# The load of the last two row biases, issued behind all other loads

## The edit

In SyncE's list the load of `rowb` moves from the eighth place to the last one before the output stores. The loads that stood behind it move up by one place. No other list changes.

```diff
     sp = [
-        ..., ('load', 'wf1_1'), ('load', 'wps'), ('load', 'rowb'),
-        ('load', 'wq2'), ('load', 'wv1'), ('load', 'wf1_0'), ('load', 'wf2_2'), ('load', 'wf1_3'), ('load', 'src1'), ('load', 'wf1_2'),
-        ('load', 'wv2'), ('load', 'wf2_1'), ('load', 'wk2'), ('load', 'rowa'), ('load', 'wpe'), ('load', 'wf2_3'), ('o3', 2), ('o3', 3),
+        ..., ('load', 'wf1_1'), ('load', 'wps'), ('load', 'wq2'),
+        ('load', 'wv1'), ('load', 'wf1_0'), ('load', 'wf2_2'), ('load', 'wf1_3'), ('load', 'src1'), ('load', 'wf1_2'), ('load', 'wv2'),
+        ('load', 'wf2_1'), ('load', 'wk2'), ('load', 'rowa'), ('load', 'wpe'), ('load', 'wf2_3'), ('load', 'rowb'), ('o3', 2), ('o3', 3),
     ]
```

More of the change, by code:

```diff
@@ L73, in program_steps @@
     sp = [
-        ('load', 'x'), ('load', 'wq1'), ('load', 'src0'), ('load', 'wk1'), ('load', 'wf2_0'), ('load', 'wf1_1'), ('load', 'wps'), ('load', 'rowb'),
-        ('load', 'wq2'), ('load', 'wv1'), ('load', 'wf1_0'), ('load', 'wf2_2'), ('load', 'wf1_3'), ('load', 'src1'), ('load', 'wf1_2'),
-        ('load', 'wv2'), ('load', 'wf2_1'), ('load', 'wk2'), ('load', 'rowa'), ('load', 'wpe'), ('load', 'wf2_3'), ('o3', 2), ('o3', 3),
+        ('load', 'x'), ('load', 'wq1'), ('load', 'src0'), ('load', 'wk1'), ('load', 'wf2_0'), ('load', 'wf1_1'), ('load', 'wps'), ('load', 'wq2'),
+        ('load', 'wv1'), ('load', 'wf1_0'), ('load', 'wf2_2'), ('load', 'wf1_3'), ('load', 'src1'), ('load', 'wf1_2'), ('load', 'wv2'),
+        ('load', 'wf2_1'), ('load', 'wk2'), ('load', 'rowa'), ('load', 'wpe'), ('load', 'wf2_3'), ('load', 'rowb'), ('o3', 2), ('o3', 3),
     ]
```

## The program it belongs to

```python
x = layernorm(tgt, ln1)                      # (16, 112, 256)
q, k, v = split(x @ sa_wqkv)                 # causal, padded self-attention
result = tgt + merge(softmax(mask(q k^T * C**-0.5)) v) @ sa_wproj + sa_bproj
xq, xs = layernorm(result, ln2), layernorm(src, ln2)     # src (16, 375, 256)
k2, v2 = split(xs @ ed_wkv); q2 = xq @ ed_wq             # cross-attention
result = result + merge(softmax(q2 k2^T * C**-0.5) v2) @ ed_wproj + ed_bproj
h = relu(layernorm(tgt, ln3) @ ff_w1 + ff_b1)            # 256 -> 1024
result = result + h @ ff_w2 + ff_b2
```

## Where the time went without the edit

| | |
|---|---|
| time, median of 3 runs | 80.48 us (80.29 to 82.85) |
| profiled execution, its own time | 80.37 us |
| span of its slowest core (core 3) | 78.8 us; the other cores 77.1 to 77.5 us |
| TensorE matmul busy | 71.7 us (91%) |
| VectorE busy | 48.1 us (61%) |
| ScalarE busy | 41.9 us (53%) |
| GpSimd busy | 10.0 us (13%) |
| input read | 5.55 MB |

### Profiler output for the unedited kernel

One profiled execution on the slowest core, in us unless ns is written; L12 is line 12 of the kernel. 1 busy time (PEld: TensorE's weight loads), 2 busy tenths in 40 slices (PEclk: granted clock), 3 DMA queues, 4 the chain that ended last, 5 costly groups with the idle time before them and its releaser, 6 DMA issues.

```text
span 78.8 us, 1935 instructions; the slowest of 8 cores (77.1 to 78.8 us)
## 1 busy us (share of the span) xinstructions
PE 71.7 (91%) x768; PEld 48.2 (61%) x768; DVE 48.1 (61%) x124; ACT 41.9 (53%) x69; POOL 10.0 (13%) x22
## 2 busy tenths in 40 slices
PE   2988897669999999999999999999999999999960
PEld 1354776558877586776473576384447877778620
DVE  3256783954959935537999798710979608103660
ACT  2401591663999943807735656564747855736000
POOL 4912000700036002000002000000021300000000
DMA  0898989999960000000000000000000000000003
GB/s 0 242 174 207 349 200 280 303 246 278 310 213 27 0 8 0 0 0 0 0 0 0 12 0 0 0 0 0 0 0 8 0 8 0 0 0 8 0 20 96
DMA packets 3260, 5.89 MB, mean 75 GB/s; under 512 B 394, under 2 KB 730, under 8 KB 3252
## 3 DMA queue, kind: packets, MB, share of 16 engines
q1 hardware_dynamic: 3252, 5.78, 27.1%
HBM read 5.55 MB, written 0.23 MB: 73 GB/s over the span
## 4 chain that ended last, share of the span: by engine, by line
PE 64%; DMA 13%; DVE 11%; SPq 6%; issue 2%; POOL 1%
PE misc L652 23%; DMA wv_sb<-wv 13%; PE xb L771 9%; PE pvb L822 6%; PE xb L791 6%; PE misc L843 5%; PE misc L854 5%; SPq L373 5%; DVE negm L580 3%; DVE xs L512 3%; PE xb L784 2%; PE misc L822 2%; PE misc L835 1%; DVE stats L497 1%; PE xb L750 1%
## 5 line engine op out<-in xcount | busy, mean ns | idle before, releaser
L485 ACT ACTIVATE prob<-xb 125x896 f32<-125x896 f32 (+1 forms) x16 | 13.8, 917 | 5.9 <-PE xb L791 5.5
L588 DVE TENSOR_REDUCE negm<-xb 112x2 f32<-112x750 f32 x8 | 7.5, 936 | 6.4 <-PE xb L771 6.4
L476 ACT ACTIVATE mcopy<-xb 112x750 f32<-112x750 f32 x8 | 6.4, 796 | 7.6 <-PE xb L771 7.6
L652 PE MATMUL misc<-xT,wf_sb 128*128 128x224 f32 x32 | 7.5, 361 | 0.0
L771 PE MATMUL xb<-k2t,q2z 32*112 32x375 f32 x64 | 7.2, 517 | 0.2
L611 DVE STREAM_TRANSPOSE ot<-pvb 128x512 f32<-128x512 f32 (+1 forms) x4 | 2.6, 647 | 7.7 <-PE misc L822 4.9
L592 DVE TENSOR_REDUCE negm<-mcopy 112x2 f32<-112x750 f32 x8 | 7.2, 923 | 0.0
L400 POOL TENSOR_TENSOR rstd<-veps,mhalf 125x3 f32<-125x3 f32 (+2 forms) x5 | 3.5, 709 | 25.3 <-DVE veps L505 25.3
L652 PE MATMUL misc<-wv_sb,xsT 128*125 128x256 f32 x24 | 6.4, 391 | 0.0
L822 PE MATMUL pvb<-prob,v 125*17 125x112 f32 (+1 forms) x208 | 6.1, 260 | 0.0
L652 PE MATMUL misc<-xsT,wk_sb 128*128 128x375 f32 x16 | 6.0, 500 | 0.0
(11 more groups left out here) (99 smaller groups left out, 115.6 us busy)
## 6 DMA issues: line engine op xcount, KB each, us to landing
wf_sb<-wf SPq DMA_DIRECT2D x8, 256.0 KB, 11.1
xs<-src SPq DMA_DIRECT2D x2, 336.0 KB
wk_sb<-wk SPq DMA_DIRECT2D x2, 256.0 KB, 9.2
wv_sb<-wv SPq DMA_DIRECT2D x2, 256.0 KB, 11.0
wq1v_sb<-wq1v SPq DMA_DIRECT2D x1, 266.5 KB, 3.4
wps_sb<-wps SPq DMA_DIRECT2D x1, 256.0 KB, 8.0
wq_sb<-wq SPq DMA_DIRECT2D x1, 256.0 KB, 9.9
wpe_sb<-wpe SPq DMA_DIRECT2D x1, 256.0 KB, 11.1
```

The costliest lines, as they stand in the source:

```text
L476: act.held(A(mcopy[:, slot, :, :], xb[0:T, 2:4, 0:S], ACT.Copy), s_xf, upto(s_xf, (("max2", *s[1:]), 1))).then_inc(s_mc, 1)
L485: i = A(prob[0:n, slot_of(s, jp), :, :], xb[0:n, 2 * jp:2 * jp + 2, 0:MP * T], ACT.Exp, scale=SCALE)
L588: i = V.tensor_reduce(most, xb[0:T, 0:2, 0:S], axis=AX_X, op=ALU.max, negate=True)
L652: i = M(dst, lhs(k), rhs(k), start=(k == 0), stop=(k == n - 1))
```

## On the chip

Slower: a run takes 14.2% more time than it did.

| | before | after |
|---|---|---|
| time, median | 80.55 us | 91.67 us |
| range | 80.29 to 82.85 us (4 runs) | 91.55 to 92.81 us (4 runs) |
| ratio | | 1.142 (95% interval 1.131 to 1.154) |
| profiled execution, its own time | 80.37 us | 92.81 us |
| span, slowest core | 78.8 us (core 3) | 91.2 us (core 2) |

The kernel became 11.1 us slower. The profiled execution of the kernel after is the longest of its four; the other three took 91.55 to 91.73 us.

What follows compares the result with a forecast made beforehand. The prediction took the kernel, where the change acts, as bound by the in-order work of GpSimd, VectorE and TensorE. It summed 80.48 + 9.0 (wait) + 1.3 (colder TensorE) = 90.8 us, range 88.3 to 93.0.

Steps and rivals of the forecast that it cites:

- That the load lands when the traffic ends: In SyncE's queue: rowb, now behind all other loads, lands at 25.0 us, when the loads ended before, total traffic being unchanged.
- The strongest case against: DMA queue: rowb's 2 KB pieces pass before the big loads finish, landing by about 17 us; 80.4 us; within 2% given 0.03.
- The shift of VectorE and TensorE by 9.0 us: GpSimd's late rstd delays VectorE's normalisation; second max1 reduction starts at 27.7 instead of 18.73 us, and TensorE stands too.
- Nothing is given back: TensorE, nearly always busy afterwards, cannot catch up; earlier other loads save the 1.3 us wait for wv only inside the hole.
- The colder TensorE: After some 8 us idle, TensorE runs a second cold stretch adding 1 to 2 us, partly hidden by VectorE's reductions; 1.3 taken.
- The sum: Whole kernel: 80.48 us before, plus 9.0 of wait and 1.3 of cold TensorE, gives 90.8 us.

## Review

### Why the prediction was right, and which of its terms were off

**The main cause.** GpSimd works through its list in order. The addition of the two late row biases stood second in it, ahead of the rstd of the first src batch, though its result is first read at 31 to 33 us in the kernel before. With its load issued behind all others, that addition could not start before 23.7 to 26.0 us on the eight cores (before: 12.4 to 14.0), and the rstd, whose input was ready at 14 us on the slowest core, waited behind it. By this wait the second max1 reduction (VectorE's row maxima for the self-attention's softmax of the second batch) came 9.5 us later in the mean of the cores, and behind the hole that it left on TensorE the lower granted clock cost 2.1 us more. Two runs show that this wait is the cause. With the load left last and only the addition moved behind the other early GpSimd steps, the kernel took 80.85 us (80.46 before); the 0.4 us that is left is not the load's place, as with the load in its old place and the addition moved it took 80.94 us. With all transfers as before and only the addition made to wait for the last load, it was slower by a ratio of 1.141; the change itself has 1.142.

**That the load lands when the traffic ends: right.** The landing was put at 25.0 us, worked out on core 3 from the landing of the load that was then third from last; core 3 started the addition at 24.72, the eight cores at 24.5 in the mean. The Trainium skill, "DMA: Bandwidth & Descriptors", section "Queues, rings and completion order", says that each DMA engine consumes its descriptors in ring order, though a later one may finish its write before an earlier one; the trace agrees in so far as the addition starts between 23.7 and 26.0 us, as the traffic stops, and on no core earlier. The strongest case against, that the small pieces would be let through by 17 us, did not come about.

**The shift of VectorE and TensorE by 9.0 us: right in mechanism, a little low.** GpSimd's late rstd holds back VectorE's normalisation, and that the second max1 reduction behind it and TensorE's transposes. This reduction began later by 9.46 us in the mean of the eight cores, from 17.54 to 27.01 us. The forecast took the one core that was latest before (18.73 us, and 1.3 us behind its neighbours); that core shifted by 8.55, the others by 8.9 to 11.4. TensorE stood idle for 6.0 to 8.2 us there; the forecast had some 8. The time is that of the slowest core, and in the profiled execution after this was core 2, on which the load landed last (its addition began at 25.96 us).

**Nothing is given back: right.** The forecast held that TensorE, nearly always busy afterwards, cannot catch up, and that loads which land earlier only lengthen its wait. On core 3 TensorE reached its last step ahead of the hole 1.26 us earlier than before (18.32 against 19.58 us) and then stood idle for 8.17 us. From the first transpose of the attended values to VectorE's last operation it is 49.0 to 49.1 us on every core, before and after.

**The colder TensorE, put at 1.3 us: right in mechanism, too small.** The stretch from the second max1 reduction to that transpose grew from 8.36 to 10.45 us in the mean of the cores, by 2.1 us, and by 1.3 to 2.8 on single ones. That it is the clock is shown by the changed kernel with 39 extra matmuls that fill TensorE's hole: the reduction is as late (26.9 us in the mean), the granted clock 1.00, the stretch 8.4 us again, and the time 88.94 in place of 91.67 us. With only 26 of them the clock still fell to 0.50 on every core of the profiled execution, the stretch was 10.3 us and the time 91.33 us, so it is not the extra matmuls as such. The forecast had expected 1 to 2 us, partly hidden behind VectorE's reductions. Little was hidden: on core 2 the clock stayed at 0.50 from about 28 to 38 us, far beyond the reductions, which ended at 30.6, into work on which TensorE was the limit. The Trainium skill, "TensorE: Matmul & The Clock Gate", section "What's actually happening", says that a gate ahead of the array passes half of the pulses after idleness and all of them after sustained work; the trace agrees with the two levels, 0.50 and 1.00.

**The sum.** 9.46 us of wait and 2.09 us of clock give 11.5 us on the mean core (VectorE's last operation from 74.90 to 86.44 us); the time of the slowest core grew by 11.1, from 80.55 to 91.67. The forecast was 9.0 and 1.3 and 90.8 us: both terms were a little small. On core 3, from which they were worked out, they came to 8.55 and 1.32 us; that the 1.3 fits there is luck, as it was a guess within 1 to 2 us and that core lost least. That 90.8 comes within 0.9 us of the time is in part luck too: core 3 was late by itself in the profile before, which made the wait look shorter, and another core was the slowest after.

### What to carry to other kernels

Before a load is put later in a queue, look not at when its data is used in the end but at the first step that waits for it, and at what stands behind that step in the same engine's list: here a 0.7 us addition that nobody needed for another 8 us held back a 0.9 us step on which the whole kernel hung. If the load is to go last, the step that waits for it goes behind the urgent ones too; then the order of the queue cost nothing that could be measured.
To a hole on TensorE add what the clock takes behind it, which here was over a fifth as much again as the wait (2.1 us behind 9.5).

### What the runs showed of the hardware that was not expected

The clock took long to come back. On core 2 of the changed kernel TensorE was busy for 7.98 of the 8 us from 30 to 38 us, and the granted clock was 0.50 up to 36 and 0.54 in the window from 36 to 38; only the next one reads 1.00.

A hole much shorter than the 6 to 8 us of the changed kernel lowers it as well. With 26 filling matmuls and then 2.4 us of idleness, core 3 read 0.84 in the window from 26 to 28 us and 0.50 in the next. Core 7, with 3.0 us of idleness and then a wait of 0.65 us, fell to 0.50 at about 29 us. Core 0 had only 0.85 us of idleness, then waits of 0.65 and 0.60 us, and fell too: 0.77 in the window from 30 to 32 us, 0.50 in the next. With 34 filling matmuls, 5 more in the place of those waits, 1.3 us of idleness and one wait of 0.25 us left, core 3 stayed at 1.00.

At the start of the program the granted clock reads 1.00 in every window, yet seven matmuls of 512 columns took 3.14 us, 1.1 columns per ns, the pace of the later stretch at 0.50 (four of 112 columns in 0.37 us, 1.2 per ns). There the pace of the matmuls tells more than the clock's column.

In the kernel before, VectorE's normalisation of the second src batch, three instructions on 125 x 256 float32 elements, took 1.06 us on the five cores where GpSimd's addition of `rowa` began in its last 0.2 us or later, and 2.0 to 2.1 us on the three cores where the two ran at the same time. What slows it was not tested.
